# A two-layer perceiver on eight cores: first-attention transposes moved up, key projection moved down, loads issued early, keys read back in five groups

### Which function is being tuned?

```python
x = x + xattn0(layernorm(x), ctx, ctx, mask0, ...)       # one head, 2048 keys
x = x + decay_memory(layernorm(x), ...)                  # 128 steps, as one masked product
x = x + moe0(layernorm(x), ...)                          # 8 experts, top 2, gelu
x = x + xattn1(layernorm(x), ctx, ctx, group, mask1, ...)# 16 heads of 8 columns, 2048 keys
x = x + self_attention(layernorm(x), ...)                # one head, causal
x = x + soft_moe(layernorm(x), ...)                      # 16 experts of 64 slots

def xattn1(query, key_in, value, group_prob, mask, ...):
    q, k, v = heads(query @ wq + bq), heads(key_in @ wk + bk), heads(value @ wv + bv)
    logits = einsum('bhqd,bhkd->bhqk', q, k) / sqrt(8) + (1 - mask) * -1e9
    attn = softmax(logits) * group_prob
    return heads_joined(einsum('bhqk,bhkd->bhqd', attn, v)) @ wo + bo
```

### Which lines change?

It has these parts:

- The first attention: `project_keys(1)` goes from ahead of the first transposes to behind scores 2 and 3; its high part goes from VectorE to ScalarE. The two one-column products of the row sums go behind the first transposes.
- The decay's `+ 1` on VectorE goes to the head of its program, so that ScalarE can take its logarithm sooner.
- The loads of `third` and of `g_t` are issued with the others, without a wait; `mask1` ahead of `slots`. The last `low` part of the first half is saved behind the first two parts of the second half.
- Keys come back in five groups, of 2, 2, 4, 4 and 4 heads, with no load between.
- In the first mixture `low_part(2)` goes ahead of the router's ranks, `low_part(3)` behind the products with the gates. Statistics of the slot embeddings go to another gap, and `mask1` is widened on ScalarE some 10 us earlier.
- GpSimd no longer waits for the queries' parts ahead of adding the values' bias; it takes the embeddings' inverse roots first.
- Fillers: "first exponentials" 9 to 3, and new ones of 1, 2 and 1 in the first attention.

```diff
-KEY_GROUPS = ((0, 4), (4, 8), (8, 12), (12, 16))
+KEY_GROUPS = ((0, 2), (2, 4), (4, 8), (8, 12), (12, 16))
-BUSY = {"loads": 9, "reading out": 1, ..., "first exponentials": 9,
+BUSY = {"loads": 9, "folded queries": 1, "first scores": 2, "second quarter": 1, "reading out": 1, ..., "first exponentials": 3,
@@ sync
+            sp.dma_start(mask1[:, :].bitcast(I32), a["mask1"]).then_inc(s["mask1_in"], 16)
             sp.dma_start(se[:, :, :], a["slots"]).then_inc(s["slots_in"], 16)
-            sp.dma_start(mask1[:, :].bitcast(I32), a["mask1"]).then_inc(s["mask1_in"], 16)
+            sp.dma_start(third[:, :], a["third"]).then_inc(s["third_in"], 16)
+            sp.dma_start(g_t[:, :, :], a["g_t"]).then_inc(s["g_in"], 16)
...
             save(0, 1)
-            sp.dma_start(third[:, :], a["third"]).then_inc(s["third_in"], 16)
-            sp.wait_ge(s["k_low"], 2)
-            save(0, 2)
-            sp.wait_ge(s["k_high1"], 2)
+            sp.wait_ge(s["k_high1"], 3)
             save(1, 0)
             sp.wait_ge(s["k_middle"], 4)
             save(1, 1)
+            sp.wait_ge(s["k_low"], 2)
+            save(0, 2)
             sp.wait_ge(s["k_low"], 4)
             save(1, 2)
...
-                if n == 0:
-                    sp.dma_start(g_t[:, :, :], a["g_t"]).then_inc(s["g_in"], 16)
@@ gpsimd
+            pool.wait_ge(s["se_var"], 1)
+            pool.tensor_tensor(se_rstd[:, :], se_ve[:, :], minus_half[:, :], ALU.pow).then_inc(s["se_root"], 1)
             pool.wait_ge(s["third_in"], 16)
-            pool.wait_ge(s["q_parts"], PARTS)
             for half in range(2):
                 ...
-            pool.wait_ge(s["se_var"], 1)
-            pool.tensor_tensor(se_rstd[:, :], se_ve[:, :], minus_half[:, :], ALU.pow).then_inc(s["se_root"], 1)
@@ scalar
             quarter_part("middle", 0)
+            quarter_part("high", 1)
...
             copy_values(0)
+            act.wait_ge(s["mask1_in"], 16)
+            act.activation(mask1[:, :], mask1[:, :].bitcast(I32), ACT.Identity, bias=masked, scale=-MASKED)\
+               .then_inc(s["mask1_ready"], 1)
...
             copy_values(3)
-
-            act.wait_ge(s["mask1_in"], 16)
-            act.activation(mask1[:, :], mask1[:, :].bitcast(I32), ACT.Identity, bias=masked, scale=-MASKED)\
-               .then_inc(s["mask1_ready"], 1)
@@ vector
             normalise(x[0], 0)
+            dve.wait_ge(s["decay_exp"], 1)
+            dve.tensor_scalar(e1col, e1col, 1.0, None, ALU.add).then_inc(s["decay_one"], 1)
...
             copy_p0(0)
-            high_part(1)
+            (the row sums, which stood ahead of mask_scores0(0))
             copy_p0(1)
...
-            normalise(x[2], 2)
+            normalise(x[2], 2, lambda: embedding_statistics(0, 1, 2))
...
+            low_part(2)
             (the router's ranks)
-            low_part(2)
             dve.wait_ge(s["router_exp"], 1)
             link(dve.scalar_tensor_tensor(out=wts, in0=rank, scalar=1.5, in1=ex, op0=ALU.is_lt, op1=ALU.mult))
-            low_part(3)
             for k in range(2):
                 (the products with the gates)
+            low_part(3)
...
             mask_scores(0)
             mask_scores(1)
-            dve.wait_ge(s["se_root"], 1)
-            (se_shift, now behind the second head)
@@ tensor
+            keep_busy("folded queries", 1)
...
-            (the row sums)
+            keep_busy("first scores", 2)
...
             project_keys(0)
-            project_keys(1)
             transpose_first(0)
+            (the row sums)
+            keep_busy("second quarter", 6)
             transpose_first(1)
             scores0(2)
             scores0(3)
+            project_keys(1)
             transpose_first(2)
```

More of the change, by code:

```diff
@@ L44 @@
 PAIRS_OF_HEADS = HEADS // 2
-KEY_GROUPS = ((0, 4), (4, 8), (8, 12), (12, 16))
+KEY_GROUPS = ((0, 2), (2, 4), (4, 8), (8, 12), (12, 16))
 QUERY_GROUPS = ((0,), (1, 2, 3), (4, 5, 6, 7), (8, 9, 10, 11), (12, 13, 14, 15))
 QUERY_BANKS = (3, 4, 5, 6, 7)
-BUSY = {"loads": 9, "reading out": 1, "gates' rows": 3, "queries' rows": 3, "query parts": 4, "first exponentials": 9,
+BUSY = {"loads": 9, "folded queries": 1, "first scores": 2, "second quarter": 1, "reading out": 1, "gates' rows": 3, "queries' rows": 3, "query parts": 4, "first exponentials": 3,
         "soft mixture's rows": 5, "normalised heads": 2, "output's rows": 2, "self attention's rows": 4,
@@ L89 @@
 mask0_ready mask1_ready s0_psum s0_masked s0_exp s0_bases s0_factors pt0_psum pt0_ready pt0_late o0_psum o0_ready y0_psum y0_taken
-kp_psum k_high0 k_high1 k_left k_middle k_low k_saved keys_in0 keys_in1 keys_in2 keys_in3 vp_psum v_copied v_ready
+kp_psum k_high0 k_high1 k_left k_middle k_low k_saved keys_in0 keys_in1 keys_in2 keys_in3 keys_in4 vp_psum v_copied v_ready
 decay_exp decay_one decay_log rw_psum rw_ready v0_psum v0_ready st_psum sm_ready ro_psum
@@ L261, in save @@
                 sp.dma_start(k_dram[half, p].rearrange("d h t -> h d t"), k_parts[:, p, at]).then_inc(s["k_saved"], 16)
-            sp.wait_ge(s["k_high0"], 2)
+            sp.wait_ge(s["k_high0"], 1)
+            sp.wait_ge(s["k_high1"], 1)
             save(0, 0)
@@ L596, in _ @@
                .then_inc(s["qp_ready"], 1)
[L597 to L602, removed]
             def mask_scores0(q):
@@ L622, in left_over @@
                 at = slice(q * 512, (q + 1) * 512)
-                if q < 2:
-                    dve.wait_ge(s["k_high0"], q + 1)
+                if q == 0:
+                    dve.wait_ge(s["k_high0"], 1)
                 else:
-                    dve.wait_ge(s["k_high1"], q - 1)
+                    dve.wait_ge(s["k_high1"], q)
                 dve.scalar_tensor_tensor(out=left[:, at], in0=ps[:, KEY_BANKS[q], :], scalar=w["wk1_b"], in1=k_parts[:, 0, at],
@@ L655, in _ @@
             copy_p0(0)
-            high_part(1)
+            dve.wait_ge(s["row_psum"], 1)
+            dve.tensor_copy(row_sums, ps[:, 5, 0:2]).then_inc(s["row_taken"], 1)
+            dve.wait_ge(s["row_taken"], 1)
+            step(dve.tensor_scalar(rowc, row_sums[:, 0:1], row_sums[:, 1:2], -S0_SCALE, ALU.add, ALU.mult))
             copy_p0(1)
@@ L742, in _ @@
                    .then_inc(s["hw_ready"], 1)
+            low_part(3)
             link(dve.tensor_reduce(pair, wts, AX_X, ALU.add))
             step(dve.reciprocal(pair, pair))
-            embedding_statistics(0, 1, 2, 3)
+            embedding_statistics(3)
             dve.wait_ge(s["ht_psum"], 2)
@@ L756, in _ @@
             keep_transpose(3)
+            dve.wait_ge(s["third_in"], 16)
             dve.wait_ge(s["q1_psum"], 1)
@@ L765, in _ @@
             link(dve.tensor_tensor(xb[:, :], x[3], w["wo1_b_rows"], ALU.add))
+            dve.tensor_tensor(sg, w["slot_g"], w["scale"], ALU.mult).then_inc(s["gain_ready"], 1)
+            dve.tensor_tensor(sbias, w["slot_b"], w["scale"], ALU.mult).then_inc(s["gain_ready"], 1)
             for t in range(8):
@@ L771, in _ @@
                .then_inc(s["se_var"], 1)
-            dve.wait_ge(s["third_in"], 16)
-            dve.tensor_tensor(sg, w["slot_g"], w["scale"], ALU.mult).then_inc(s["gain_ready"], 1)
-            dve.tensor_tensor(sbias, w["slot_b"], w["scale"], ALU.mult).then_inc(s["gain_ready"], 1)
             def mask_scores(i):
@@ L811, in _ @@
             mask_scores(1)
-            dve.wait_ge(s["se_root"], 1)
-            dve.scalar_tensor_tensor(out=se_shift[:, :], in0=se_mv[:, :, 0:1].rearrange("p t o -> p (t o)"), scalar=-1.0,
-                                     in1=se_rstd[:, :], op0=ALU.mult, op1=ALU.mult).then_inc(s["se_shift"], 1)
             for i in range(HEADS):
@@ L822, in _ @@
                     mask_scores(i + 2)
+                if i == 1:
+                    dve.wait_ge(s["se_root"], 1)
+                    dve.scalar_tensor_tensor(out=se_shift[:, :], in0=se_mv[:, :, 0:1].rearrange("p t o -> p (t o)"),
+                                             scalar=-1.0, in1=se_rstd[:, :], op0=ALU.mult, op1=ALU.mult)\
+                       .then_inc(s["se_shift"], 1)
             sum_partials(PAIRS_OF_HEADS - 2)
@@ L1012, in _ @@
             project_keys(0)
-            project_keys(1)
             transpose_first(0)
+            pe.wait_ge(s["fold_ready"], 2)
+            mm(ps[:, 5, 0:1], xt, folds[:, 128:129], start=True, stop=True)
+            pe.wait_ge(s["fold_src"], 1)
+            mm(ps[:, 5, 1:2], ones[:, :], t2[:, 0:1], start=True, stop=True).then_inc(s["row_psum"], 1)
+            keep_busy("second quarter", 6)
             transpose_first(1)
```

### What does the profiler show before the change?

One profiled execution on the slowest core, in us unless ns is written; L12 is line 12 of the kernel. 1 busy time (PEld: TensorE's weight loads), 2 busy tenths in 40 slices (PEclk: granted clock), 3 DMA queues, 4 the chain that ended last, 5 costly groups with the idle time before them and its releaser, 6 DMA issues.

```text
span 159.0 us, 2934 instructions; the slowest of 8 cores (155.1 to 159.0 us)
## 1 busy us (share of the span) xinstructions
PE 137.4 (86%) x1108; PEld 95.0 (60%) x1108; DVE 115.6 (73%) x252; ACT 91.2 (57%) x152; POOL 54.7 (34%) x66
## 2 busy tenths in 40 slices
PE   7999698778618998899999999996898759999990
PEld 7935493666416785556666665664757646455680
DVE  1435958897797539999999999997345357989630
ACT  3495535556511765999879898988312205853330
POOL 5400001100195006667676767666771010000000
PEclk9999999999995569999999999999999999999997
DMA  5899990744799999999700000005980000000000
GB/s 135 167 222 322 406 349 18 244 125 145 148 161 301 196 192 204 173 375 398 247 25 0 2 4 0 2 4 132 218 181 0 0 0 0 0 4 0 2 2 8
DMA packets 4703, 20.33 MB, mean 128 GB/s; under 512 B 784, under 2 KB 1296, under 8 KB 3600
## 3 DMA queue, kind: packets, MB, share of 16 engines
q1 hardware_dynamic: 4688, 20.13, 48.2%
HBM read 18.54 MB, written 1.59 MB: 127 GB/s over the span
## 4 chain that ended last, share of the span: by engine, by line
PE 66%; DVE 12%; issue 9%; DMA 7%; ACT 1%; SPq 1%; POOL 1%; POOLq 0%; DVEq 0%; ACTq 0%
PE ps L1130 18%; PE ps L1149 9%; PE ps L1111 6%; PE ps L948 6%; DMA keys_space<-k_dram 5%; PE ps L1245 4%; PE ps L971 3%; PE ps L1000 2%; DVE lg L785 2%; PE ps L1092 2%; PE ps L979 2%; DMA k_dram<-saved 2%; PE ps L1254 2%; PE ps L1265 2%; PE ps L1272 2%
## 5 line engine op out<-in xcount | busy, mean ns | idle before, releaser
L361 POOL TENSOR_TENSOR weighted<-pc,g_t 128x512 f32<-128x512 f32 x30 | 37.8, 1282 | 26.9 <-ACT pc L475 26.9
L785 DVE CUSTOM_DVE_ANT_0 lg<-ps,mask 128x2048 f32<-128x2048 f32 x16 | 36.6, 2290 | 4.0 <-PE ps L1111 3.5
L466 ACT ACTIVATE lg<-lg,cols 128x2048 f32<-128x2048 f32 x16 | 32.0, 2003 | 8.2 <-DVE cols L785 8.1
L1130 PE MATMUL ps<-start,lg 128*128 128x128 f32 x256 | 34.9, 281 | 0.9 <-ACT lg L466 0.9
L1130 PEld LDWEIGHTS ps<-start,lg 128*128 128x128 f32 x256 | 28.0, 143 | 12.6 <-issue 7.5
L795 DVE TENSOR_TENSOR weighted<-ps,g_t 128x512 f32<-128x512 f32 x34 | 21.7, 683 | 4.4 <-PE ps L1130 4.4
L948 PE MATMUL ps<-ones 128*128 128x128 f32 x96 | 16.9, 333 | 1.0 <-POOL ones L322 1.0
L475 ACT ACTIVATE pc<-ps 128x512 f32<-128x512 f32 x30 | 16.2, 584 | 2.4 <-PE ps L1130 2.4
L1149 PE MATMUL ps<-weighted,v 128*32 128x256 f32 x256 | 16.7, 384 | 0.0
L948 PEld LDWEIGHTS ps<-ones 128*128 128x128 f32 x96 | 15.6, 246 | 1.8 <-POOL ones L322 1.0
L320 POOL TENSOR_TENSOR rstd<-ve,minus_half 128x1 f32<-128x1 f32 x6 | 3.3, 543 | 35.6 <-DVE ve L572 35.6
(11 more groups left out here) (234 smaller groups left out, 220.7 us busy)
## 6 DMA issues: line engine op xcount, KB each, us to landing
keys_space<-k_dram SPq DMA_DIRECT2D x8, 384.0 KB
early<-in_wu SPq DMA_DIRECT2D x1, 2048.0 KB, 24.3
context<-in_wg SPq DMA_DIRECT2D x1, 2048.0 KB, 30.0
keys_space<-in_bgu SPq DMA_DIRECT2D x2, 1024.0 KB, 10.6
k_dram<-saved SPq DMA_DIRECT2D x6, 256.0 KB, 3.1
context<-in_ctx_t SPq DMA_DIRECT2D x2, 512.0 KB, 7.1
early<-in_mask SPq DMA_DIRECT2D x4, 256.0 KB, 8.5
context<-in_ctx_r SPq DMA_DIRECT2D x2, 512.0 KB, 9.2
```

The lines of the kernel that those rows point to most:

```text
L361: pool.tensor_tensor(weights[i // 2 % 2][:, 4 * q:4 * q + 4, i % 2, :], pc[:, n % COPIES, :].rearrange("p (c n) -> p c n", c=4), g_t[:, 4 ...
L466: act.activation(ring[i % 3], ring[i % 3], ACT.Exp, bias=mn[:, i % 3:i % 3 + 1], scale=-1.0, accum_out=den1[:, i:i + 1]).then_inc(s["exp_r ...
L785: dve.tensor_tensor_reduce(ring[i % 3], ps[:, 0:4, :].rearrange("p a n -> p (a n)"), mask1[:, :], 1.0, FAR, ALU.add, ALU.min, mn[:, i % 3: ...
L1130: ins = tp(ps[:, bank, n * 128:(n + 1) * 128], ring[i % 3][:, c * 128:(c + 1) * 128], ident)
```

### What were the times without the change?

| | |
|---|---|
| time, median of 3 runs | 164.11 us (160.09 to 172.1) |
| the profiled execution | 160.77 us |
| its span on the slowest core (7) | 159.0 us (the cores: 155.1 to 159.0) |
| granted TensorE clock, mean of that core | 0.962 |
| busy: TensorE / VectorE / ScalarE / GpSimd | 137.4 / 115.6 / 91.2 / 54.7 us |
| chain that ended last | TensorE 66%, VectorE 12%, issue 9%, DMA 7% |

### Did it help?

Faster: a run takes 3.4% less time than it did.

| | before | changed |
|---|---|---|
| time, median of 4 runs each | 162.98 us (160.09 to 172.1) | 154.9 us (153.65 to 155.74) |
| ratio to the kernel before, 95% interval | | 0.9663 (0.9608 to 0.9718) |
| the profiled execution | 160.77 us | 154.15 us |
| its slowest core, span | core 7, 159.0 us | core 2, 152.3 us |
| spans of the eight cores | 155.1 to 159.0 us | 149.0 to 152.3 us |

The kernel became 3.4% faster.

The account below looks back on a forecast made before the run. The prediction took the way into the second attention, with its wait for the first keys, as the bound. Minus 7.6 us at the first transposes plus 1 us for the clock, on 160.8, gave 154.2 us, range 150.5 to 158.0.

Parts of the forecast that it names:

- main mechanism: Way into the second attention: halving the first key group and moving the g_t load bring head 0's keys sooner.
- The keys' arrival: Into the second attention: half of the 7.5 us wait, less perhaps 2 us fixed latency, puts keys at about 44.
- The queries' parts: Into the second attention: there at 43.7 before, about 1 us sooner, as scores 2 and 3 no longer wait.
- The move of the group weights' load: Second attention's first keys: taking the 1 MB g_t load from behind them helps bring them at about 44.
- VectorE's hold: Ahead of the first mask: VectorE no longer loses 2.3 us to a one-column product beside GpSimd's value bias.
- The first transposes: Head 0, second attention: they follow the exponentials at once, at 49.5 in place of 57.1, minus 7.6 us.
- The cost of the clock: Second attention's start: plus 1 us, as six fillers may still leave TensorE at 0.50 for some microseconds.
- The step on the first attention: First attention: the later low part of the last key quarter eats its gain, so nothing was added.
- The idle stretch: Way into the second attention: TensorE idles until the keys arrive and its granted clock falls from 1.00 to 0.50.
- The two terms of the sum: Minus 7.6 us at the first transposes and plus 1 us for the clock, net minus 6.6 on 160.8.

### Why was the prediction right, and where it was not?

The forecast was 154.2 us with a range of 150.5 to 158.0, and 154.9 us was measured, a ratio of 0.9663 (0.9608 to 0.9718). Direction, size and main mechanism were right. Several steps were not, and part of the close hit is luck, as the last point says.

- **The main cause is how much is read back before the first head can start.** With the first group of keys at two heads, head 0's scores started 5.1 us after the first read was issued, with four heads 9.0 us (medians over eight cores). The group is read by four transfers in either case, so what counts is their size and not their number. Put back alone, the four groups made the changed kernel 0.988 (0.9833 to 0.9926) of the kernel before in place of 0.9663, which is 3.5 of the 5.4 us gained.
- **The keys' arrival came out right, but not by its own working.** The prediction put it at about 44 in place of 48.3 us, from half of a wait of 7.5 us "less a fixed latency of perhaps 2 us". Half of the whole wait gives 44.5, half of what lies above 2 us gives 45.5. On the slowest core the keys landed at 43.94. No run shows a fixed part of 2 us: from last issue to landing the changed kernel took 3.17 us with two heads and 7.04 with four (medians), which is more than twice as much; counted from the first issue, 5.07 and 8.91 us, the same pair leaves 1.2 us that do not grow with the size (an estimate). The queries' parts came 1.0 us sooner, as it said.
- **The move of the group weights' load brought little of what it was credited with.** Their 1 MB load was thought to hold back the first keys although it stood behind them. With the load put back there the keys came 0.7 us later, the third head's mask 0.2 us later, and the ratio was 0.9717 (0.9651 to 0.9782), not told apart from the changed kernel.
- **VectorE's hold was seen rightly, and it is the second condition of the gain.** The prediction said that a VectorE step of 2.3 us beside GpSimd's bias sums would no longer stand ahead of the first mask. In the kernel before it cost nothing: the step ended at 48.45 us, and the scores that the mask needs at 49.33. With the smaller group alone the scores came early, but the mask started 3.1 us behind them instead of 1.2, and the third head's mask gained 1.8 us. With GpSimd's order changed too it gained 2.0 more, counted from the issue of the keys. Undone in the changed kernel, that order put the first mask 1.8 and the third head's 1.2 us later. The times of those runs do not resolve this part; the traces do. The Trainium skill, in "SBUF — State Buffer", section "SBUF: two separate sides", describes a port pair that VectorE, in a step with two SBUF inputs or in a mode that uses both ports, and GpSimd lock against each other for a whole instruction. By that rule such a step of a few elements ends with the other engine's sum, and the trace agrees: 1.59 and 2.31 us, each ending with one of GpSimd's two 2.3 us sums, while the step between them took 0.15 us. The mask, which reads one of its inputs from PSUM, took its 2.29 us beside such a sum too.
- **The first transposes were mis-sized.** They were to follow the exponentials at once, at 49.5 in place of 57.1 us (57.28 in the timeline), which is 7.6 us. On the slowest core they came at 50.41, 0.6 us behind the end of the exponentials, as the three fillers left still took 1.65 us at the lower clock. The term was 6.9 us.
- **The cost of the clock was put a little low.** One us was added for a clock that stays at 0.50. The twelve transposes took 2.77 us at it where the kernel before had 1.87, the scores behind them 1.00 in place of 0.60, and between the first transposes and the third head's mask the gain shrank from 6.9 to 5.6 us, so it cost 1.3.
- **The step on the first attention was wrong in its reason.** It said that a later low part eats what the first attention gains, and set nothing for it. On cores whose first scores ran at 2.4 GHz there was nothing to eat: keys were issued at 36.8 us before and 37.3 after. But on four of eight cores of the kernel before those scores ran at the lower clock, for part of the time at least, and their keys were issued at 38.6 us; in the changed kernel no core did so. With this part undone four cores were slow again and had the longest spans, up to 155.3 us beside 152.3; with only its three new groups of fillers taken out, six were. Over all kernels traced, one execution each, 3 of 40 cores were slow with these fillers and 29 of 48 without. The worth of the part is the clock on the slower cores, and its products of ones bring it, not the order of the transposes. In time it measured 0.8 points (0.9745 with the part undone), which lies within the intervals, so its worth in time is not shown.
- **The idle stretch explains the lower clock only in part.** The prediction laid the fall of the clock to TensorE's wait for the keys. On the slowest core that wait went down from 3.84 to 0.54 us, and the clock fell all the same, for as long as before (10.2 us). On cores 4 and 6 of the changed kernel, with the shortest waits (0.29 and 0.27 us), it fell for 3.4 us only. Fewer fillers still paid: nine in place of three cost 1.1 us at the third head's mask, and the ratio with nine was 0.9742 (0.9678 to 0.9805), not told apart.
- **That 6.6 us were forecast and 6.6 us separate the two profiled executions is luck.** The two terms of the sum came out at 5.6 us, 1.0 less than forecast. The slowest core of the kernel before had lost some 1.7 us at its very end, where the store of its output landed 3.2 us after its issue and the other cores' stores 1.4 or 1.5. The changed kernel's slowest core had no such delay, and its end was 1.1 us quicker. The ratio, which rests on more executions, is a gain of 5.4 us.

### What carries over to other kernels?

Where a stage starts on data that were written out and are read back, make the first read as small as the first unit of work needs; what is issued behind it matters much less. Then look at what every other engine does in the time won, for two short steps that a neighbour's long instruction stretched to 1.6 and 2.3 us were hidden as long as the keys were later still. And as the slowest of eight cores sets the time, compare all cores: without a few products of ones early in the kernel, the cores with slow first scores issued their keys 1.2 to 2.6 us later than the others (medians, six kernels). Look at the slowest core's end as well, before a gain is read from it.

### What was not expected of the hardware?

- The lower clock could last long while TensorE was busy, and its length differed from core to core. On the changed kernel's core 2 the granted clock stood at 0.50 from 43.7 to 54.0 us, though TensorE was busy in all of that time but the first 0.3 us. Its rows around the fall and the rise:

```profile
42.00:44.00 2.00, 1.06 (x14) 0.67 (x15) 1.74 (x15) 0.77 (x2) 0.04 (x1) 0.93 0.62 164
44.00:46.00 2.00, 2.00 (x18) 1.16 (x20) 0.83 (x1) 0.00 (x0) 2.00 (x2) 0.50 0.90 195
...
52.00:54.00 2.00, 2.00 (x10) 0.91 (x8) 0.97 (x2) 2.00 (x3) 0.00 (x0) 0.51 1.04 213
54.00:56.00 2.00, 2.00 (x18) 1.71 (x16) 1.84 (x1) 0.60 (x1) 1.86 (x2) 1.00 1.09 217
```

  Core 4 of the same launch fell later and for 3.4 us only:

```profile
46.00:48.00 2.00, 1.41 (x33) 1.23 (x30) 2.00 (x1) 1.09 (x2) 2.00 (x2) 1.00 1.07 227
48.00:50.00 2.00, 1.69 (x10) 1.30 (x10) 1.21 (x3) 1.80 (x1) 2.00 (x2) 0.74 0.98 160
50.00:52.00 2.00, 2.00 (x10) 1.78 (x10) 1.69 (x3) 1.48 (x4) 1.63 (x1) 0.50 0.98 180
52.00:54.00 2.00, 2.00 (x16) 1.41 (x15) 1.53 (x3) 1.86 (x3) 0.00 (x0) 0.91 1.01 221
```

  Over eight cores the stretch at 0.50 lasted 10.2 or 13.7 us in the kernel before, with waits for the keys of 3.3 to 4.8 us; 3.4 to 10.2 us in the changed kernel, with waits of 0.3 to 1.3 us; and 6.8 or 10.2 us with nine fillers. What else decides it, these runs do not show.
- Not all cores of one launch see the same clock. The same first scores took 1.96 us on some cores and up to 3.78 on others. On core 7 of the kernel before, one of the slow ones, the granted-clock column stood at 1.00 over that stretch; on core 0, another, it had 0.50 from 9 to 11 us. The duration of an instruction told more than the column.
- The read-back moves little. In the changed kernel with four groups the first group has 448 KB more than with five, and head 0's scores started 8.96 - 5.11 = 3.85 us later after the first issue, which is an estimate of 119 GB/s. All transfers of the core together ran at 162 to 252 GB/s in that stretch (40 to 50 us, core 7 before and core 2 changed).
